# Second expert layer: seven experts' results gathered during the last expert, the last expert's rows gathered apart

**Profile.** One profiled execution on the slowest core, in us unless ns is written; L12 is line 12 of the kernel. 1 busy time (PEld: TensorE's weight loads), 2 busy tenths in 40 slices (PEclk: granted clock), 3 DMA queues, 4 the chain that ended last, 5 costly groups with the idle time before them and its releaser, 6 DMA issues. The chain is left out here.

```text
span 2021.4 us, 23706 instructions
## 1 busy us (share of the span) xinstructions
PE 1667.0 (82%) x8164; PEld 1262.0 (62%) x8165; DVE 736.6 (36%) x1589; ACT 512.1 (25%) x1137; POOL 241.2 (12%) x278
## 2 busy tenths in 40 slices
PE   4487878789989994699994999899729978988892
PEld 2476756663359994577762444455427778988882
DVE  6995599956560223000004444234320000000003
ACT  2134444420012221122211333345302212122210
POOL 0002343430020000100001000122030000000003
PEclk9555988769989996799996999689858989989996
DMA  6500223121020022799924000100254415455503
GB/s 176 192 1 22 85 88 97 45 106 52 0 83 1 1 84 90 279 333 308 322 69 161 16 16 8 29 0 0 75 178 184 183 57 198 167 202 201 201 19 114
DMA packets 91442, 224.65 MB, mean 111 GB/s; under 512 B 11176, under 2 KB 24888, under 8 KB 82593
## 3 DMA queue, kind: packets, MB, share of 16 engines
q1 hardware_dynamic: 84129, 204.33, 29.1%
q0 software_dynamic: 7168, 18.45, 2.9%
HBM read 198.99 MB, written 23.76 MB: 110 GB/s over the span
## 5 line engine op out<-in xcount | busy, mean ns | idle before, releaser
L1757 PE MATMUL pair_ph<-g_XT,slot_W 128*128 128x240 f32 (+6 forms) x1024 | 197.2, 358 | 42.3 <-issue 42.3
L1757 PEld LDWEIGHTS pair_ph<-g_XT,slot_W 128*128 128x128 f32 x1024 | 184.2, 203 | 54.8 <-issue 44.4
L1766 PE MATMUL pair_py<-g_NY,slot_W 128*128 128x240 f32 (+6 forms) x1024 | 182.1, 340 | 4.3 <-ACT g_NY L1712 3.2
L1766 PEld LDWEIGHTS pair_py<-g_NY,slot_W 128*128 128x128 f32 x1024 | 171.5, 190 | 14.9 <-ACT g_NY L1712 5.2
L1676 DVE TENSOR_SCALAR g_NY<-pair_py,pair_b2e 128x240 f32<-128x240 f32 (+6 forms) x32 | 13.9, 434 | 405.4 <-PE pair_py L1766 405.4
L1512 PE MATMUL ffn_py<-slot_W,g_XT 128*125 128x512 f32 x256 | 111.9, 595 | 0.7 <-issue 0.5
L1424 DVE TENSOR_TENSOR ffn_Y<-ffn_py,ffn_b2r 125x512 f32<-125x512 f32 x8 | 5.5, 691 | 247.5 <-PE ffn_py L1512 247.5
L1712 ACT ACTIVATE g_NY<-pair_ph,pair_b1e 128x240 f32<-128x240 f32 (+6 forms) x128 | 55.5, 434 | 142.9 <-PE pair_ph L1757 142.8
L1098 PE MATMUL mlp_ph<-g_XT,slot0a_W 128*128 128x200 f32 x512 | 90.2, 337 | 0.7 <-ACT g_XT L1032 0.7
L1458 ACT ACTIVATE g_XT<-ffn_ph,ffn_b1e 128x125 f32<-128x125 f32 x128 | 46.7, 365 | 166.2 <-PE ffn_ph L1493 166.2
L1098 PEld LDWEIGHTS mlp_ph<-g_XT,slot0a_W 128*128 128x128 f32 x512 | 87.9, 193 | 1.0 <-issue 1.0
(11 more groups left out here) (357 smaller groups left out, 2765.5 us busy)
## 6 DMA issues: line engine op xcount, KB each, us to landing
slot_W<-in_e_w_dram SPq DMA_DIRECT2D x28, 4096.0 KB, 23.5
slot0a_W<-in_e_w_dram SPq DMA_DIRECT2D x4, 4096.0 KB, 23.2
slot0a_W<-in_ctxT_dram SPq DMA_DIRECT2D x8, 1083.0 KB, 9.8
slot0a_rows<-in_ctx_dram SPq DMA_DIRECT2D x8, 960.0 KB
rows<-slot0a_W SPq DMA_DIRECT2D x1, 6400.0 KB
pair_XE<-rows SPq DMA_DIRECT2D x8, 768.0 KB, 4.5
results<-pair_Y POOLq DMA_DIRECT2D x8, 768.0 KB, 4.1
front_Wf<-in_Wf_dram SPq DMA_DIRECT2D x8, 512.0 KB, 3.5
```

Of the source, the lines that this page charges most:

```text
L1757: ins = pe.matmul(ph[:, f % 4, 0:w], W1[:, k, f * 128:(f + 1) * 128], XET[:, k, 0:w], start=k == 0, stop=k == KD - 1)
L1766: ins = pe.matmul(py[:, m % 2, 0:w], W2[:, f, m * 128:(m + 1) * 128], HT[:, f, 0:w], start=f == 0, stop=f == KF - 1)
```

**Timings so far.**

| | before |
|---|---|
| time, median of 3 runs (lowest to highest) | 2020.06 us (2018.92 to 2027.18) |
| the profiled execution, its own time | 2023.2 us |
| its span in the trace | 2021.4 us |
| TensorE busy | 1667.0 us (82%) |
| VectorE busy | 736.6 us (36%) |
| ScalarE busy | 512.1 us (25%) |
| GpSimd busy | 241.2 us (12%) |
| mean granted TensorE clock | 0.865 of full speed |

**Reference program.**

```python
idx1 = argmax(gates); idx2 = argmax(logits without idx1)      # two experts a token
w1, w2 = gate1 / (gate1 + gate2), gate2 / (gate1 + gate2)
pos1, pos2 = place of the token in its expert's list           # capacity C
h  = gelu(einsum('ecd,edf->ecf', xe, W1) + b1)                 # e=8, d=512, f=2048
ye = einsum('ecf,efd->ecd', h, W2) + b2
out = ye[idx1, pos1] * (w1 * keep1) + ye[idx2, pos2] * (w2 * keep2)
x = x + out                                                    # 8 batches x 100 tokens x 512
```

**Patch.** The router computes a second set of slots and weights. A row that lies with the last expert gets slot 0 and weight 0 in the ordinary set; `slot_last` and `wt_last` hold the slot and weight of the token's row at the last expert, or 0 and 0. In the expert stage GpSimd leaves its loop after seven experts, issues the 16 ordinary gathers from the first seven experts' part of `ye`, then writes the last expert's results, and then issues eight gathers, one a batch, by `slot_last`, into the space of the first slot's `W2`. VectorE adds three weighted rows a batch where it added two, the third behind the late gather. VectorE's loop runs over seven experts, and the eighth stands behind it as its own copy of the code.

```diff
--- before.py
+++ after.py
@@ -1159,7 +1159,8 @@
                                           "pk", "sg", "get")]
         names += ["g0"] + (["g1d"] if top == 2 else []) + (["g1", "dsum", "den", "rden", "w0", "w1"] if top == 2 else [])
         names += [f"wk{n}" for n in range(top)]
-        names += ["over", "level", "level_i"] if top == 2 else []
+        names += ["over", "level", "level_i", "is_last", "last_slot", "other_slot", "others", "last_sum", "lasts",
+                  "last_w", "last_wsum", "other_w"] if top == 2 else []
         V = Steps(c.sem("vector"), names)
         turning = [] if normed else turn_names()
         A = Steps(c.sem("scalar"), ([] if normed else ["std"]) + turning + ["exp"] + (["exp1"] if top == 2 else []))
@@ -1259,6 +1260,16 @@
                 step(dve.tensor_reduce(level[:], over[:], AX.X, ALU.add), "level")
                 step(dve.tensor_copy(G.level[:], level[:]), "level_i")
 
+                step(ts(kp[:], idx[:], -1.0, None, ALU.is_equal), "is_last")
+                step(tt(pos[:], fg[:], kp[:], ALU.mult), "last_slot")
+                step(tt(fg[:], fg[:], pos[:], ALU.subtract), "other_slot")
+                step(dve.tensor_copy(G.slot[:], fg[:]), "others")
+                step(tt(t1[:], pos[:, 0], pos[:, 1], ALU.add), "last_sum")
+                step(dve.tensor_copy(G.slot_last[:], t1[:]), "lasts")
+                step(tt(pos[:], G.wt[:], kp[:], ALU.mult), "last_w")
+                step(tt(G.wt_last[:], pos[:, 0], pos[:, 1], ALU.add), "last_wsum")
+                step(tt(G.wt[:], G.wt[:], pos[:], ALU.subtract), "other_w")
+
         @block.scalar
         def _(act):
             if not normed:
@@ -1599,6 +1610,7 @@
         pt = c.ps("pt", [128, 2, 512])
         ph = c.ps("ph", [128, 4, 512])
         py = c.ps("py", [128, 2, 512])
+        got_last = slots[0].W2[0:T].rearrange("p k d -> p (k d)")[:, 0:B * D].rearrange("p (b d) -> p b d", b=B)
         s_b, s_x, s_y = (c.sem(n) for n in ("biases_in", "rows_in", "rows_out"))
         s_g = G.gathered
         s_free, s_out = c.sem("results_free"), c.sem("x_out")
@@ -1608,7 +1620,7 @@
         AT = Steps(c.sem("columns"), [f"t{k}" for k in range(KD)])
         A = Steps(c.sem("scalar"), ["b1"] + [f"h{f}" for f in range(KF)], ahead=1)
         V = Steps(c.sem("vector"), ["b2"] + [f"y{m}" for m in range(KD)] + ["z"], ahead=1)
-        VG = Steps(c.sem("combined"), [f"x{n}_{b}" for b in range(B) for n in range(top)])
+        VG = Steps(c.sem("combined"), [f"{n}_{b}" for b in range(B) for n in ("x0", "x1", "last")])
         block = c.block()
 
         def turn_bank(k):
@@ -1657,7 +1669,7 @@
                     next_ones(2 * i + u, slots[1 - u])
             next_ones(E - 2, slots[1], rows=False)
             for b in range(B):
-                sp.wait_ge(*VG(f"x{top - 1}_{b}"))
+                sp.wait_ge(*VG(f"last_{b}"))
                 sp.dma_start(out[b], G.X[:, b, :]).then_inc(s_out, 16)
             sp.wait_ge(s_out, 16 * B)
 
@@ -1665,7 +1677,8 @@
         def _(dve):
             dve.sem_inc(V.sem, len(V.names))
             dve.wait_ge(s_b, 32)
-            with dve.Fori(0, E) as e:
+
+            def expert(e):
                 dve.wait_ge(*V(f"y{KD - 1}", e - 1))
                 dve.tensor_copy(b2e[:], b2c[:, bass.ds(e, 1), :].rearrange("p o m -> p (o m)")).then_inc(*V.done("b2"))
 
@@ -1676,12 +1689,16 @@
                         dve.tensor_scalar(YT[:, m, 0:w], py[:, m % 2, 0:w], b2e[:, m:m + 1], None,
                                           ALU.add).then_inc(*V.done(f"y{m}"))
 
-                by_level(nc, dve, "pair_rows", level_of(dve, e), [(V, V.next)], rows)
+                by_level(nc, dve, f"pair_rows{next(calls)}", level_of(dve, e), [(V, V.next)], rows)
                 dve.wait_ge(s_free, e + 1)
                 dve.wait_ge(*P("z", e))
                 for n, r in enumerate(rows_of):
                     ins = dve.tensor_copy(Y[0:r, n, :], row_bank(n)[0:r, :])
                 ins.then_inc(*V.done("z"))
+
+            with dve.Fori(0, E - 1) as e:
+                expert(e)
+            expert(E - 1)
             for b in range(B):
                 dve.wait_ge(s_g[b], 16 + 32)
                 for n in range(top):
@@ -1689,6 +1706,10 @@
                         dve.wait_ge(*VG(f"x{n - 1}_{b}"))
                     dve.scalar_tensor_tensor(G.X[:, b, :], got[:, n, b, :], G.wt[:, n, b:b + 1], G.X[:, b, :],
                                              ALU.mult, ALU.add).then_inc(*VG.done(f"x{n}_{b}"))
+                dve.wait_ge(s_g[b], 16 + 48)
+                dve.wait_ge(*VG(f"x{top - 1}_{b}"))
+                dve.scalar_tensor_tensor(G.X[:, b, :], got_last[:, b, :], G.wt_last[:, b:b + 1], G.X[:, b, :],
+                                         ALU.mult, ALU.add).then_inc(*VG.done(f"last_{b}"))
 
         @block.scalar
         def _(act):
@@ -1784,7 +1805,8 @@
 
             pool.memset(Y[:], 0.0).then_inc(s_free, 1)
             ye_v = ye.rearrange("(e r) d -> e r d", e=E)
-            with pool.Fori(0, E) as e:
+
+            def write(e):
                 pool.wait_ge(*V("z", e))
                 one = ye_v[bass.ds(e, 1)].rearrange("o r d -> (o r) d")
                 pool.dma_start(one[0:R * whole, :].rearrange("(n r) d -> r n d", n=whole), Y[:, 0:whole, :]).then_inc(s_y, 16)
@@ -1792,10 +1814,17 @@
                     pool.dma_start(one[R * whole:cap, :], Y[0:rows_of[-1], whole, :]).then_inc(s_y, 16)
                 pool.wait_ge(s_y, NX * e + NX)
                 pool.sem_inc(s_free, 1)
+
+            with pool.Fori(0, E - 1) as e:
+                write(e)
             for b in range(B):
                 for n in range(top):
-                    pool.indirect_dma_start(got[:, n, b, :], None, ye[:, :],
+                    pool.indirect_dma_start(got[:, n, b, :], None, ye[0:(E - 1) * cap, :],
                                             bass.IndirectOffsetOnAxis(ap=G.slot[:, n, b:b + 1], axis=0)).then_inc(s_g[b], 16)
+            write(E - 1)
+            for b in range(B):
+                pool.indirect_dma_start(got_last[:, b, :], None, ye[:, :],
+                                        bass.IndirectOffsetOnAxis(ap=G.slot_last[:, b:b + 1], axis=0)).then_inc(s_g[b], 16)
 
 
 
@@ -2670,6 +2699,7 @@
         G.gathered = [c.sem(f"gathered{b}") for b in range(B)]
         G.mv, G.rs = c.sb("mv", [T, B, 2]), c.sb("rs", [T, 2, B])
         G.slot, G.wt = c.sb("slot", [T, 2, B], I32), c.sb("wt", [T, 2, B])
+        G.slot_last, G.wt_last = c.sb("slot_last", [T, B], I32), c.sb("wt_last", [T, B])
         G.far, G.level = c.sb("far", [1, 1], I32), c.sb("level", [1, E], I32)
         G.xe0 = nc.dram_tensor("rows0", (E * CAP0 + NTOK, D), F32, kind="Internal").ap()
         G.ye0 = nc.dram_tensor("results0", (E * CAP0, D), F32, kind="Internal").ap()
```

**After the run.** The edit hardly moved the run time (-0.32%).

| | before | changed |
|---|---|---|
| time, median of 17 runs each (lowest to highest) | 2022.23 us (2016.31 to 2027.44) | 2014.88 us (2007.60 to 2023.17) |
| ratio, with its 95% interval | | 0.9968 (0.9955 to 0.9981) |
| the profiled execution, its own time | 2023.2 us | 2018.27 us |
| its span in the trace | 2021.4 us | 2016.6 us |
| stretch from VectorE's last copy of results to the end of the span | 35.7 us | 29.2 us |

A forecast was written before the change was run, and what follows sets the result against it. VectorE's additions were to bound the end: first late gather lands at about 1996.1, then 0.77 us for batch 0 and 7 times 2.31 us, to about 2013.0 against 2018.56, saving 5.5 us; predicted 2014.5 us, range 2009 to 2019.5.

The forecast's parts named there:

- within 0.5%: Whole kernel: time within 0.5% of the kernel before, chance 0.81; faster by over 0.5% had 0.12, slower 0.07.
- GpSimd's gathers set the end before, and sixteen fit under the last expert: Kernel end: sixteen gathers, about 1.40 us each, set the time; their some 22 us fit in GpSimd's 37.25 us idle.
- VectorE takes over as the limit: Kernel end: VectorE's three additions a batch, 2.31 us, exceed GpSimd's 1.40 us for a gather.
- Only half: Kernel end: 11 us sooner if the eight late gathers were the limit; VectorE's additions and their order leave 5.5 us.
- The sum: Kernel end: first late gather lands at about 1996.1, then 0.77 us and 7 times 2.31 us, to about 2013.0.
- The start of the late additions: Kernel end: first late gather issued by 1992.83, landing at about 1996.1, when batch 0's late addition of 0.77 us follows.
- The router's nine new steps cost nothing: Router: nine steps of some 0.2 us end near 1497.5, while its scatters run to 1505.1, so no cost.
- The way to a slower end: Late gathers: common row 0 lands slowly; over 3.2 us a gather the gain is gone, at 4.5 us about 2030 us.

**Why the prediction was right, and which term was mis-sized.**

**The main cause.** The sixteen gathers that stood behind the last expert's write are now issued while TensorE works on the last expert; only the eight late gathers, which fetch the last expert's own rows, stand behind it. From VectorE's last copy of results to the end, the kernel took 35.7 us before and takes 29.2 us now, 6.5 us less, and the timed runs give the same 0.32% (0.9968, 0.9955 to 0.9981). With the sixteen early gathers put back behind the write and all else of the change kept, the kernel was slower than before, 1.0038 (1.0019 to 1.0057), with 47.4 us in that stretch. GpSimd reached its first gather behind the write 5.3 us after the copy in that kernel too, against 6.0 us before, so about 0.7 us of the 6.5 us belong to the rest of the edit and 5.8 us to the hiding.

**The time.** 2014.5 us was predicted, in a range of 2009 to 2019.5 us, with "within 0.5%" as the likeliest case; 2014.88 us was measured, a change of 0.32%. That the time was met within 0.4 us is luck: the prediction took 5.5 us off the 2020.06 us of three runs, while the median of 17 runs of the kernel before was 2022.23 us and the medians differ by 7.4 us, so two misses of about 2 us cancel. The saving is the fairer test, 5.5 us predicted and 6.5 us measured.

**GpSimd's gathers set the end before, and sixteen fit under the last expert: right.** The sixteen early gathers ran from 1956.21 to 1977.04, and GpSimd then waited 10.67 us for the last results.

**VectorE takes over as the limit: right.** Three additions a batch, two of early rows and one of the late row, were predicted at 2.31 us and took 2.31 us; the last late gather was issued by 2003.72, and the last addition started 9.2 us later, with VectorE at work without a wait in between. When the late row was added in two halves, the stretch grew by 5.9 us for eight more additions: VectorE had no time to spare. When all early additions were made ahead of the late ones, it shrank by 3.4 us to 25.8 us.

**"Only half" of 11 us: mis-sized.** With gathers as the limit the prediction saw 11 us to be saved, and gave half of them back to VectorE's order of additions. Taking that order away gave back 3.4 us, and the whole came to 35.7 - 25.8 = 9.9 us and not 11. The sum had let gathers land at one fixed distance behind their issue; but with VectorE out of the way the last three gathers ran beside the stores of the first batches, and landed 5.3 to 5.5 us after the end of their issue. With the stores held back until all additions were done they took 2.6 to 3.3 us. So about a third of the gain that came within reach went to VectorE's order, not half.

**The start of the late additions: 1.5 us too late.** The prediction put the first late row at 10.4 us after VectorE's last copy (1996.1 less 1985.74); it was there after 8.9 us (1996.33 less 1987.42). GpSimd reached its first late gather 0.7 us sooner than it had reached its first gather before, and that gather was used 3.6 us after its start, where the sum had 4.35 us. Against that, the additions from the first late row on took 0.4 us more than the sum had, as the next two batches waited 0.18 and 0.52 us for their late rows. The 5.5 us predicted and 6.5 us measured differ by that.

**The router's nine new steps cost nothing: right.** They ended at 1499.53, GpSimd's issue of the last row scatter at 1506.96, 7.4 us later.

**The way to a slower end, late gathers slowed by the common row 0: it didn't come.** In the kernel with all early additions first, the late gathers took 4.4 us in the median from issue to landing; with tokens' own, different rows fetched instead of row 0 they took the same 4.4 us, and the stretch was no shorter (26.5 against 25.8 us).

What isn't settled: runs of one kernel scatter by 10 us and more, so the difference of 3.4 us between the orders of additions is read from one trace of each (the ratios, 0.9968 and 0.9952, have overlapping intervals). The 0.7 us by which GpSimd comes to its first late gather sooner do not come from the hiding, as the kernel with the early gathers put back had them too. More than half of them lie ahead of the last write, which GpSimd starts 0.29 us after the copy (1987.71 less 1987.42) and not 0.67 us (1986.41 less 1985.74). That write now stands outside GpSimd's loop, which may be the reason; it was not tried alone.

**What to carry to other kernels.**

When work is moved off the last chain, price the engine that comes next, at its own rate and in its own program order: here GpSimd's late gathers took 1.42 us a batch, but VectorE's additions took 2.31 us, and a third of the gain within reach was lost to additions whose data had long been there (the last pair of early gathers was issued by 1977.04 and landed within 4.0 us of its issue; its additions came at 2011.31). What can be done early should stand early in every engine's order, not only in that of the engine that was the limit. And stores that start as soon as a batch is ready can hold up the loads still to come: the last three gathers landed 5.3 to 5.5 us after their issue beside them, and 2.6 to 3.3 us without. Once such loads set the end, their landing time has to be taken with the stores running.

**What the runs showed of the hardware.**

GpSimd's issue of an indirect gather took 1.01 us in the changed kernel while VectorE mostly stood still (the early ones from the third on) and up to 1.29 us beside VectorE's additions. In a kernel that adds each late row in two halves, VectorE adds without a pause from 1993.12 on, and from there the issues alternate between 1.34 us and 1.14 or 1.15 us:

```profile
1992.11 1.01 POOL L1830 DMA_INDIRECT slot_W<-results,g_slot_last  x1 [0.30 <-issue]
...
1993.42 1.34 POOL L1830 DMA_INDIRECT slot_W<-results,g_slot_last  x1 [0.30 <-issue]
...
1995.07 1.14 POOL L1830 DMA_INDIRECT slot_W<-results,g_slot_last  x1 [0.31 <-issue]
1996.52 1.34 POOL L1830 DMA_INDIRECT slot_W<-results,g_slot_last  x1 [0.30 <-issue]
```

In the kernel before, two issues took 1.42 and 1.45 us beside additions, and with the early gathers put back behind the write one took 1.51 us. But not every issue beside an addition grew: with all early additions first, one that began at 2010.07, 0.01 us after an addition, took 1.01 us.

The Trainium skill, page "SBUF — State Buffer", section "SBUF: two separate sides", says that a VectorE instruction with two inputs in SBUF, against a GpSimd instruction that reads SBUF, is one of those that take the shared port pair for the whole instruction, and that the other side is then blocked. An estimate by that page and the measured length of an addition: an issue, which reads its slot numbers from SBUF, might wait up to 0.75 us; measured were 0 to 0.5 us more. That this port is the reason is not shown.

With all early additions made first, late gathers took up to 6.5 us from issue to landing beside SyncE's stores, and at most 4.5 us with the stores held back. The Trainium skill, page "DMA: Bandwidth & Descriptors", section "Issuing engines are not separate DMA queues", says that transfers issued from SyncE and GpSimd run on the same DMA engines and interleave. The trace with the stores agrees: from 2008 to 2018 the packets of GpSimd's queue took 36.4% of the sixteen DMA engines' time and those of SyncE's queue 35.0%.
